# A graph layer: raw weights kept out of the first chunk's buffer, and the second block's statistics right behind the first's

## The diff under test

The buffers of the raw weights are dealt out anew, so that rows 5, 6 and 7 of `arena` (which hold the slot of the first chunk) take none; the loads and the waits of the gathers follow from that. On VectorE the statistics of block 1 come right behind those of block 0, its factors behind the comparison `less`, and the index products and the linear weights change places. On TensorE the first hidden projection is cut in two, with an index product between the halves.

```diff
--- before.py
+++ after.py
@@ -117,7 +117,7 @@
 
         x_all = arena[0:PR, 0:T * D].rearrange("p (t d) -> p t d", t=T)
         wrow = [arena[:, D * i:D * i + D] for i in list(range(T + 2))] + [wraw[:, i, :] for i in range(2)]
-        W_BUFS = [wrow[i] for i in (*range(T + 2), T + 2, T + 3, 0, 1)] + [wrow[T + 2 + r % 2] for r in range(KD)]
+        W_BUFS = [wrow[i] for i in (0, 1, 2, 3, 4, T, T + 1, T - 2, T - 1, T + 2, T + 3, 0, 1, 2, 3, 4)] + [wrow[T + 2 + r % 2] for r in range(KD)]
 
         nrow = first_w(0, N)
         passed_row = first_w(N, 1875)[0:RP].bitcast(bf16).rearrange("p (k n) -> p k n", k=RK)
@@ -350,21 +350,20 @@
                 for cut in CUTS:
                     sp.dma_start(xr_tab[rows, :].rearrange("(t p) w -> p t w", p=PR)[cut], XRs[cut, 2 * b:2 * b + 2, :]).then_inc(xr_stored, 16)
 
+            W_AT = ((0, 1), (2, 3), (4, 5), (6,), (7, 8))
             for b in range(NB):
                 sp.wait_ge(xn_ready, 2 * b + 2)
-                load_w(2 * b)
-                load_w(2 * b + 1)
+                for i in W_AT[b]:
+                    load_w(i)
                 store_rows(b)
                 if b >= 2:
                     store_tables(b - 2)
+            sp.wait_ge(xT_pe, 4 * NB)
+            load_w(9)
             load_w(10)
-            load_w(11)
             store_tables(NB - 2)
-            sp.wait_ge(xT_pe, 4 * NB)
-            load_w(12)
-            load_w(13)
-            for i in range(14, 16):
-                sp.wait_ge(w_pe, i - 13)
+            for i in range(11, 16):
+                sp.wait_ge(w_pe, i - 10)
                 load_w(i)
             sp.wait_ge(xT_stored, 16 * NB)
             sp.wait_ge(xl_stored, 32 * NB)
@@ -391,7 +390,7 @@
             load_xb(0)
             load_xb(1)
             for i in range(2):
-                sp.wait_ge(w_pe, 2 * KD - 3 + i)
+                sp.wait_ge(w_pe, 10 + i)
                 load_w(2 * KD + i)
             for u in range(QC - 2):
                 store_sums(u)
@@ -476,8 +475,8 @@
                 pool.wait_ge(tab_here[q // TABS], 16 * min(TABS, QC - q // TABS * TABS))
                 if q >= RING:
                     pool.wait_ge(sums, q - RING + 1)
-                else:
-                    pool.wait_ge(w_pe, (KD, KD + 3, 2 * KD, 2 * KD)[q])
+                elif q:
+                    pool.wait_ge(w_pe, (9, 14, 16)[q - 1])
                 for j in range(G):
                     g.indirect_dma_start(XL[:, r, j, :], None, xl_tab[:, :],
                                          bass.IndirectOffsetOnAxis(TAB[:, q, j:j + 1], 0)).then_inc(xl_here[r], 16)
@@ -853,16 +852,36 @@
             at.add(v.tensor_copy(rmsw[:, :], ps[3][:, 0:KD]))
             row_stats(0)
             row_factors(0)
+            row_stats(1)
             dve.wait_ge(rows_found, 1)
             for i in range(RK):
                 c = slice(512 * i, min(512 * i + 512, N))
                 last = TT(less[:, c], ps[5 + i][0:PR, 0:c.stop - c.start], nrow[0:PR, c], ALU.is_lt)
             last.then_inc(less_ready, 1)
             at.wait()
+            row_factors(1)
             dve.wait_ge(ld_wd, 64)
             for k in range(KD):
                 last = TS(wd[:, k, :], wd[:, k, :], rmsw[:, k:k + 1], None, ALU.mult)
             last.then_inc(wd_ready, 1)
+
+
+            dve.wait_ge(edges_counted, 1)
+            v.memset(ix[:, 2, T:], float(E))
+            v.tensor_copy(ix[:, 2, 0:T], ps[3][0:PR, 0:T]).then_inc(first_edges, 1)
+            dve.wait_ge(first_edges, 1)
+            first = ix[:, 2, 0:T]
+
+            def floor_div(to, a, d, margin, w):
+                at.link(TS(ix[:, w, 0:T], a, 1.0 / d, -margin, ALU.mult, ALU.add))
+                at.link(TS(to, ix[:, w, 0:T], RNE, -RNE, ALU.add, ALU.add))
+
+            floor_div(ix[:, 4, 0:T], first, G, 0.45, 3)
+            at.link(STT(ix[:, 5, 0:T], ix[:, 4, 0:T], -float(G), first, ALU.mult, ALU.add))
+            at.link(TS(ix[:, 5, 0:T], ix[:, 5, 0:T], 0.5, None, ALU.is_gt))
+            dve.wait_ge(next_edges, 1)
+            at.link(TT(ix[:, 6, 0:T], ps[3][0:PR, 16:16 + T], first, ALU.is_gt))
+            TT(ix[:, 7, 0:T], ix[:, 5, 0:T], ix[:, 6, 0:T], ALU.mult).then_inc(unaligned, 1)
             TS(att2[:, :], att8[:, :], NEG_SLOPE, None, ALU.mult)
             at.link(TS(att8[:, :], att8[:, :], 1.0 - NEG_SLOPE, None, ALU.mult))
             for i, w in enumerate((wl, wr)):
@@ -870,26 +889,6 @@
                 last = RED(wlin[:, :, H * i:H * i + H], heads_view(tmpX), AXX, ALU.add)
                 at.link(last)
             dve.sem_inc(wlin_ready)
-
-
-            dve.wait_ge(edges_counted, 1)
-            v.memset(ix[:, 2, T:], float(E))
-            v.tensor_copy(ix[:, 2, 0:T], ps[3][0:PR, 0:T]).then_inc(first_edges, 1)
-            dve.wait_ge(first_edges, 1)
-            first = ix[:, 2, 0:T]
-
-            def floor_div(to, a, d, margin, w):
-                at.link(TS(ix[:, w, 0:T], a, 1.0 / d, -margin, ALU.mult, ALU.add))
-                at.link(TS(to, ix[:, w, 0:T], RNE, -RNE, ALU.add, ALU.add))
-
-            floor_div(ix[:, 4, 0:T], first, G, 0.45, 3)
-            at.link(STT(ix[:, 5, 0:T], ix[:, 4, 0:T], -float(G), first, ALU.mult, ALU.add))
-            at.link(TS(ix[:, 5, 0:T], ix[:, 5, 0:T], 0.5, None, ALU.is_gt))
-            dve.wait_ge(next_edges, 1)
-            at.link(TT(ix[:, 6, 0:T], ps[3][0:PR, 16:16 + T], first, ALU.is_gt))
-            TT(ix[:, 7, 0:T], ix[:, 5, 0:T], ix[:, 6, 0:T], ALU.mult).then_inc(unaligned, 1)
-            row_stats(1)
-            row_factors(1)
             at.link(TT(ix[:, 8, 0:T], ix[:, 4, 0:T], ix[:, 5, 0:T], ALU.add))
             dve.wait_ge(unaligned_sums, 1)
             at.add(v.memset(ix[:, 9, 0:T], 0.0))
@@ -987,7 +986,7 @@
                 TT(x[:, 0:5], x[:, 0:5], x[:, 5:10], ALU.add).then_inc(part_sums, 1)
 
             at.link(v.tensor_copy(att_ps, att8[:, :]))
-            dve.wait_ge(w_pe, KD + 4)
+            dve.wait_ge(w_pe, 7)
             def key_value(n):
                 t, h, bank = n // 4, n % 4 - 2, ps[n % 3][0:PR, :]
                 to = Kt[:, t % 4, 512 * h:512 * h + 512]
@@ -1312,13 +1311,15 @@
                         last = nc.tensor.transpose(ps[(4 * b + j) % 3][:, c * PR:c * PR + PR], wraw[0:PR, j // 2, at_c:at_c + 128], ident[0:PR, 0:PR])
                     last.then_inc(xT_pe, 1)
 
-            def hidden(b):
-                pe.wait_ge(xT_act, 4 * b + 4)
-                pe.wait_ge(hT_act, b)
-                for h in range(2):
+            def hidden(b, halves=range(2)):
+                if halves[0] == 0:
+                    pe.wait_ge(xT_act, 4 * b + 4)
+                    pe.wait_ge(hT_act, b)
+                for h in halves:
                     last = chain(ps[4][:, h * BR:h * BR + BR].rearrange("p (t r) -> p t r", t=2),
                                  [(wd[:, k, h * 128:h * 128 + 128], xnT[b][:, :, k, :]) for k in range(KD)])
-                last.then_inc(hT_pe, 1)
+                if halves[-1] == 1:
+                    last.then_inc(hT_pe, 1)
 
             def left_right(b):
                 pe.wait_ge(hT_act, b + 1)
@@ -1346,9 +1347,10 @@
                 last = chain(ps[3][0:PR, t:t + 1], [(less[:, nodes], onesb[:, 0:1])] + [(passed_row[:, k, nodes], row_len[:, 0:1]) for k in range(RK)])
             last.then_inc(edges_counted, 1)
             pe.wait_ge(wd_ready, 1)
-            hidden(0)
+            hidden(0, (0,))
             pe.wait_ge(first_edges, 1)
             chain(ps[3][0:PR, 16:16 + T], [(shiftA, ix[:, 2, 0:T]), (shiftB, ix[:, 2, 1:T + 1])]).then_inc(next_edges, 1)
+            hidden(0, (1,))
             pe.wait_ge(unaligned, 1)
             mm(ps[3][0:PR, 32:32 + T], before, ix[:, 7, 0:T], start=True, stop=True)
             mm(ps[3][0:PR, 48:48 + T], ones[0:PR, 0:PR], ix[:, 7, 0:T], start=True, stop=True).then_inc(unaligned_sums, 1)
```

More of the change, by code:

```diff
@@ L865, in _ @@
             last.then_inc(wd_ready, 1)
[L866 to L872, removed]
             dve.wait_ge(edges_counted, 1)
@@ L890, in _ @@
             TT(ix[:, 7, 0:T], ix[:, 5, 0:T], ix[:, 6, 0:T], ALU.mult).then_inc(unaligned, 1)
-            row_stats(1)
-            row_factors(1)
+            TS(att2[:, :], att8[:, :], NEG_SLOPE, None, ALU.mult)
+            at.link(TS(att8[:, :], att8[:, :], 1.0 - NEG_SLOPE, None, ALU.mult))
+            for i, w in enumerate((wl, wr)):
+                at.link(TT(tmpX, w, att2[:, None, :].to_broadcast([128, 2, HID]), ALU.mult))
+                last = RED(wlin[:, :, H * i:H * i + H], heads_view(tmpX), AXX, ALU.add)
+                at.link(last)
+            dve.sem_inc(wlin_ready)
             at.link(TT(ix[:, 8, 0:T], ix[:, 4, 0:T], ix[:, 5, 0:T], ALU.add))
```

## The program it belongs to

```python
def _L0_gnn_ref(x, edge_index, rms_w, W_down, Wl, Wr, att, W_up):
    ...
    ms = jnp.mean(jnp.square(x), axis=-1, keepdims=True)
    x = x * jax.lax.rsqrt(ms + EPS) * rms_w
    x = x @ W_down
    ...
    xl = (x @ Wl).reshape(n, H, D)
    xr = (x @ Wr).reshape(n, H, D)
    msg = xl[src] + xr[dst]
    act = jnp.where(msg > 0, msg, NEG_SLOPE * msg)
    e = jnp.einsum('ehd,hd->eh', act, att)
    ...
    out = jax.ops.segment_sum(alpha[..., None] * xl[src], dst, num_segments=n)
    ...
def _L0_mix_ref(x, W_q, W_k, W_v):
    Q = _l2norm(jnp.einsum('bnd,ed->bne', x, W_q))
    K = _l2norm(jnp.einsum('bnd,ed->bne', x, W_k))
    V = jnp.einsum('bnd,ed->bne', x, W_v)
    ...
xn = _layernorm(x, axis=-1)
x = x + _L0_gnn_ref(xn, ...) + _L0_mix_ref(xn[None], W_q, W_k, W_v)[0]
x = x + _L0_ffn_ref(_layernorm(x, axis=-1)[None], ...)[0]
```

## Baseline

| | before |
|---|---|
| median of 3 runs | 1251.76 us (1251.26 to 1255.08) |
| the profiled execution's own time | 1253.3 us |
| its span | 1251.2 us |
| TensorE matmul busy | 1090.3 us (87%) |
| VectorE busy | 762.1 us (61%) |
| ScalarE busy | 606.9 us (49%) |
| GpSimd busy | 577.0 us (46%) |
| mean granted clock of TensorE | 0.927 |

### One profiled run, no edit

One profiled execution on the slowest core, in us unless ns is written; L12 is line 12 of the kernel. 1 busy time (PEld: TensorE's weight loads), 2 busy tenths in 40 slices (PEclk: granted clock), 3 DMA queues, 4 the chain that ended last, 5 costly groups with the idle time before them and its releaser, 6 DMA issues.

```text
span 1251.2 us, 12534 instructions
## 1 busy us (share of the span) xinstructions
PE 1090.3 (87%) x3366; PEld 603.4 (48%) x3366; DVE 762.1 (61%) x1142; ACT 606.9 (49%) x2165; POOL 577.0 (46%) x579
## 2 busy tenths in 40 slices
PE   6898288999888998978997987859999988999995
PEld 4786144554444444444454543324665545444442
DVE  6641788798888888976887956675544541122111
ACT  1446487897887978777887973111000000111110
POOL 0375777777777777777777700000000022222220
PEclk9899699999999999999899986569999999999998
DMA  9776345544344444447775554503333212322221
GB/s 216 233 239 193 103 146 159 161 116 140 112 123 124 113 126 128 129 122 250 243 234 179 143 170 148 192 31 124 99 103 111 83 33 74 107 83 83 83 84 46
DMA packets 77423, 168.56 MB, mean 135 GB/s; under 512 B 23220, under 2 KB 39804, under 8 KB 77355
## 3 DMA queue, kind: packets, MB, share of 16 engines
q0 software_dynamic: 40448, 87.71, 25.1%
q1 hardware_dynamic: 36349, 79.53, 19.5%
q10 hardware_dynamic: 558, 0.52, 0.1%
HBM read 134.89 MB, written 34.32 MB: 135 GB/s over the span
## 4 chain that ended last, share of the span: by engine, by line
PE 41%; POOL 24%; DVE 14%; issue 12%; DMA 5%; DVEq 2%; ACT 1%; ACTq 0%; POOLq 0%
PE ps L1292 34%; POOL arena L482 21%; DMA XR<-xr_tab,nidx 4%; POOL XR L486 3%; PE ps L1404 3%; DVE arena L969 2%; DVE arena L970 2%; DVE sc L971 2%; DVEq L1061 2%; DVE blk L1112 1%; DVE arena L987 1%; PE ps L1503 1%; DMA arena<-x_d,inv 1%; PE ps L1312 1%; PE ps L1300 1%
## 5 line engine op out<-in xcount | busy, mean ns | idle before, releaser
L482 POOL DMA_INDIRECT arena<-xl_tab,TAB x420 | 406.9, 969 | 140.3 <-issue 123.7
L1404 PE MATMUL ps<-WT,blk 128*125 128x512 f32 x960 | 424.1, 596 | 1.9 <-ACT WT L567 1.2
L637 ACT ACTIVATE arena<-arena,sc 128x64 f32<-128x64 f32 x1680 | 405.5, 333 | 1.4
L1404 PEld LDWEIGHTS ps<-WT,blk 128*125 128x125 f32 x960 | 181.8, 190 | 217.3 <-issue 212.1
L1292 PE MATMUL ps<-WT,blk 128*125 (+3 forms) x632 | 248.8, 549 | 8.3 <-DVE arena L1187 3.3
L1292 PE MATMUL ps<-arena,ident 128*128 128x256 f32 x420 | 122.2, 448 | 75.3 <-DVE arena L987 75.3
L1292 PEld LDWEIGHTS ps<-WT,blk 128*125 128x125 f32 x632 | 115.4, 190 | 128.6 <-issue 121.0
L1292 PEld LDWEIGHTS ps<-arena,ident 128*128 128x128 f32 x420 | 92.8, 225 | 115.2 <-issue 71.9
L969 DVE TENSOR_TENSOR arena<-arena,ps 128x2560 f32<-128x2560 f32 x42 | 118.5, 2821 | 1.4
L970 DVE SCALAR_TENSOR_TENSOR arena<-arena,ps 128x2560 f32<-128x2560 f32 x42 | 118.5, 2821 | 1.4
L971 DVE TENSOR_REDUCE sc<-arena 128x40 f32<-128x2560 f32 x42 | 118.4, 2820 | 1.4
(11 more groups left out here) (284 smaller groups left out, 964.3 us busy)
## 6 DMA issues: line engine op xcount, KB each, us to landing
blk<-xnT_d SPq DMA_DIRECT2D x20, 500.0 KB, 5.0
WT<-in_L_ffn_w_dram SPq DMA_DIRECT2D x4, 2048.0 KB, 16.4
arena<-xl_tab,TAB POOLq DMA_INDIRECT x420, 2.8
o_d<-oo SPq DMA_DIRECT2D x40, 128.0 KB, 1.9
xnT_d<-WT SPq DMA_DIRECT2D x5, 1000.0 KB, 6.2
q_d<-wraw SPq DMA_DIRECT2D x10, 500.0 KB
arena<-q_d SPq DMA_DIRECT2D x10, 500.0 KB
arena<-in_x_dram SPq DMA_DIRECT2D x10, 500.0 KB
```

What stands on the lines that cost most here:

```text
L482: g.indirect_dma_start(XL[:, r, j, :], None, xl_tab[:, :], bass.IndirectOffsetOnAxis(TAB[:, q, j:j + 1], 0)).then_inc(xl_here[r], 16)
L637: last = a.mul(m, m, sc[:, r, j, h:h + 1])
L1404: last = mm(ps[n % 3][0:PR, :], XB[i % 2][:, c, :], wt[:, w, c, half], start=c == 0, stop=c == KD - 1)
```

## Expected

The prediction took GpSimd's message gathers to pace the kernel from around 100 us. From 1251.8 us it took 10 us for the buffers and 2 us for the order, giving 1239.8 us; it predicted 1240 us, range 1234 to 1247.

## On the chip

Run time went down by 0.51%.

The kernel with the change takes 1245.93 us (median of 7 runs, 1241.92 to 1249.88) against 1251.76 us before: 5.8 us less. The ratio is 0.9949, with a 95% interval of 0.9935 to 0.9964, so the kernel is faster, by about half of what was predicted. The changed kernel's runs spread over 8 us, those of before over 4.

A forecast was written before the change was run, and what follows sets the result against it.

The forecast's parts named there:

- What bounds the kernel: From around 100 us GpSimd's message gathers pace the kernel; the loop and all behind it move with their start.
- some 4 us of waits inside the loop: GpSimd's idle time before the 420 gathers, less the first wait and issue: some 4 us, so it hardly waits.
- first term: Start of GpSimd's gathers: new buffers leave the first chunk waiting only for index gathers and stored tables, about 102 us; 10 us gained.
- second term: Early reorder on VectorE and TensorE: 2 to 3 us net at 46.3 us, inherited by index gathers and tables; 2 us summed.
- the price: VectorE waits for the second block of x, estimated until 20 us, delaying counts and scaled weights by about 4 us.
- The strongest way to a slower end: Late x rows hold VectorE, late weight loads hold transposes and first sums; the four-slot ring stalls GpSimd: 1257 us; slower 0.05.
- The five weight loads that now follow transposes: Weight loads 11 to 15 now follow transposes 0 to 4; they should land before they are needed.
- The nine transposes that the second chunk needs: TensorE's weight transposes ahead of the second chunk's gathers: nine needed, done by then.
- TensorE still had time to spare: TensorE has slack in the loop: 75.3 us of waits before the message sums.

## Looking back

### Why the prediction was half right

**What bounds the kernel: right, and shown.** I had said that from about 100 us on GpSimd's message gathers pace everything, so that the end moves with the start of the first gather. Over the eight kernels that start ranged over 18 us, from 98.22 to 116.25 us. From there to the end of the profiled execution they took 1138.6 us (before), 1137.3 us (the change), 1140.0 us (the new buffers alone), 1136.7 us (the new order alone), 1136.2 us (the change with the second block of x loaded ahead of the small weights), 1134.7 us (the change with that block's statistics behind the scaled weights), 1135.0 us (the change with the first gather's wait put back) and 1137.6 us (the change with 42 filler transposes on TensorE). The start does not explain the 5 us that are left. Most of them lie in the loop: from the first gather to the last gather of destination rows the executions took 604.2 to 610.5 us, and from there to the end 529.0 to 531.0 us. I had left GpSimd some 4 us of waits inside the loop; the releasers of the kernel before show 5.6 us, all ended by TensorE. Behind the loop one difference is that a group of 16 matmuls of the feed-forward part took 8.48 us before (at 1019.09 us) and 10.08 us after (at 1009.97 us); TensorE's granted clock was 0.50 for about 3 us of it before and for 6 us after.

**The main cause of the measured outcome.** The change takes 5.8 us off because GpSimd starts its first message gather 5.86 us earlier (106.77 instead of 112.63 us), and it can do so because the slot of the first chunk holds no raw weights any more. Putting back only the gather's wait for eight transposed weights moved its start to 116.25 us and the time to 1254.04 us. The buffers alone, with the old order of the statistics, gave 1245.87 us; the new order alone gave 1254.80 us, a loss of 0.21% (0.10% to 0.33%). That 5.8 and 5.86 us agree so closely is in part luck: the two profiled executions lie 7.1 us apart, 1.8 us of it gained in the loop, where GpSimd waited 3.0 us for TensorE in place of 5.6 us, and 0.6 us lost behind it. The forecast was 1240 us, with a range of 1234 to 1247 us. The time fell 1.1 us inside its slow edge although one of the two terms had the wrong sign, so the range speaks for the first term and not for the second.

**The first term of the sum, 10 us for the buffers: mis-sized.** I had the gathers start when the index gathers had ended and the tables were stored, at an estimated 102 us. With the new buffers alone the first gather started at 105.05 us, so the term is worth 7.6 us. The index gathers did end at 102.12 us, but the last store of the table xl let the gathers go only 2.93 us later. ScalarE issued that store at 99.30 us, so it took up to 5.75 us until GpSimd could start, where my 102 us had left it under 3 us. In the changed kernel with the second block's statistics moved behind the scaled weights, the chain of waits names the same store, with its start and duration:

```profile
92.49 5.48 DMA xl_tab<-blk
```

The Trainium skill ("DMA: Bandwidth & Descriptors", section "Anatomy of one DMA — SWDGE (gpsimd) path") puts a fixed cost of about 2.0 us on a transfer, most of it the receipt from the target memory, for transfers issued from GpSimd. By that fit, used for this store of 253.9 KB (two transfers) from ScalarE's queue, an estimate is 2.6 us. The trace shows about twice that, and the measurement decides. The DMA share in that kernel was 0.99 from 94 to 96 us, with weight loads issued from 92.13 us on, so the store shared its time with them; that they made it longer is not shown, as no run here took them away.

**The second term, 2 us for the new order: it had the wrong sign, and this is the step that failed.** I had put the statistics of the second block of x right behind those of the first and had seen the price (VectorE waits for the second block of x, which delays the comparison and the scaled weights) and put it at 4 us, with x there by 20 us. x came at 22.99 us and the comparison started 6.83 us later than before. The arithmetic at the second hidden projection, all from measured starts, is this. Without the wait (statistics moved behind the scaled weights) the new order brings it 7.46 us forward, from 46.30 to 38.84 us. The later comparison takes back 6.87 us against that kernel, and 3.04 us more went with TensorE's clock, nearly all of it (3.03 us) in the edge counts and the first half of the projection, which ran mostly at a granted clock of 0.50 in place of 1.00. The sum is 2.45 us later than before: 48.75 us. So the gain of the order, about what I had implied (a net of 2 to 3 us over a price of 4), was there; the wait was sized too small, and the fall of the clock behind it was in no term.

At the gathers this cost is 1.7 us, by the starts of the kernel with the buffers alone (105.05 us) and of the changed kernel (106.77 us). Each start is from one execution; the last index gather, which the changed kernel starts at 103.74 us, started at 104.14 us in the kernel that is the same up to there, with only the first gather's wait put back. The times of the pair, 1245.87 and 1245.93 us, do not show the cost; that the order costs time at the end is shown by its 0.21% alone with the old buffers. The two terms, 7.6 us less 1.7 us, give the measured 5.9 us, where 10 and 2 had been added to 12.

**The clock.** In the changed kernel TensorE was idle for 6.30 us before 28.13 us; its granted clock fell to 0.50 within that time and stayed there until about 36 us. The kernel before has such a stretch as well, later: 4.88 us of idle time ahead of 37.01 us, a clock of 0.50 from 36 to 40 us, and 16 transposes of rows of x in 3.59 us, which took 1.94 us at 1.00 in the changed kernel. The lines of the kernel before and then of the changed one:

```profile
37.01 3.59 PE L1312 MATMUL ps<-ident,wraw 125*128 125x125 f32 x16 [4.88 <-ACT wraw L579]
```

```profile
41.97 1.94 PE L1311 MATMUL ps<-ident,wraw 125*128 125x125 f32 x16
```

The new order moves the slow stretch; of the kernels here only the one with the statistics behind the scaled weights had none between 16 and 48 us. The Trainium skill ("TensorE: Matmul & The Clock Gate", section "Part 1: The HAM clock gate (the "warmup" mystery)") gives the two levels as 1.2 and 2.4 GHz, the lower one after idle time; the traces agree, with 3.59 against 1.94 us for the same 16 transposes.

**The strongest way to a slower end did not come, but half of it did.** I had feared that late rows of x hold VectorE, and that late weight loads hold the transposes and at last GpSimd. Late x rows did hold VectorE. The five weight loads that now follow transposes held nothing up: from 100 to 150 us TensorE's weight transposes wait only for ScalarE's copies (4.1 us in all) and for no load. The nine transposes that the second chunk needs were done in time, as I had said: its first gather followed at 120.52 us without a wait. TensorE still had time to spare in front of its first message sum, in the kernel before and then in the changed one:

```profile
153.76 4.63 PE L1292 MATMUL ps<-arena,ident 128*128 128x256 f32 x10 [24.59 <-DVE arena L987]
```

```profile
147.91 4.62 PE L1291 MATMUL ps<-arena,ident 128*128 128x256 f32 x10 [16.33 <-DVE arena L986]
```

GpSimd's idle time that TensorE ends inside the loop is 3.0 us against 5.6 us.

### What to carry to other kernels

An instruction moved forward on an engine that runs in order brings its own wait along, and all behind it pays: read when its input lands before you move it, since here a step that started 8.4 us earlier made the next one 6.8 us late, and the same statistics placed behind two short steps, 0.36 us later, cost none of it. When a wait is removed, ask what ends the idle time next: here the store of the last table was 2.9 us behind the index gathers. And when TensorE has an idle stretch, read the granted clock of the work behind it too, and not the length of the wait alone.

### What the runs showed of the hardware that was not expected

TensorE's granted clock can fall with much less idle time than the 6.30 us of the changed kernel. With the second block of x loaded first, TensorE was idle for only 0.97 us ahead of the edge counts (matmuls of one column each):

```profile
22.55 0.22 PE L1291 MATMUL ps<-onesb,WT 125*125 125x1 bf16 x1 [0.97 <-DVE WT L859]
```

The clock was still 1.00 until 25 us and went to 0.50 from 26 to 29 us, while TensorE was at work on these counts. The same counts with no idle time ahead of them ran at 1.00 in the kernel before. With 42 filler transposes in front, 3.09 us of idle time were left and the clock fell as well. And the same idle time did not always have the same end: 3.71 us stood ahead of the weight transposes in the kernel before and in the one with the new order alone, and they began at 0.50 in the first (103.77 us) and at 1.00 in the second (106.75 us). What sets the moment of the fall is not settled by these runs. It means that the start of a gather that waits for these transposes moves with it.
